# Expert masks by byte and broadcast transfer, a predicated copy per expert, and the roundings moved between three engines

## The chip, the cores and the metric

The kernel runs on one core of one Trainium2 chip. The metric is the device time of one execution in microseconds (us). The kernel before takes 346.83 us, the median of three runs (346.38 to 347.06).

A core has a matrix engine (TensorE, PE in the profile, whose weight loads are listed apart as PEld), VectorE (DVE), ScalarE (ACT) and GpSimd (POOL) for elementwise work, and SyncE (SP), which only issues transfers here. Each engine works through its own instruction list in order. Engines wait for each other by semaphores. SBUF is the working memory of 128 partitions; the matrix engine writes into PSUM, eight banks of 2 KB per partition.

## The reference

Two layers of gated cross-attention and feed-forward over 448 tokens (8 batches of 56) of width 128, with a context of 8 x 1500 rows. The change lies in the feed-forward of the first layer, a mixture of eight experts in which each token uses exactly one:

```python
router_logits = x @ Wr                                  # 448 x 8
expert_idx = jnp.argmax(router_probs, axis=-1)
p_max = jnp.max(router_probs, axis=-1, keepdims=True)

def expert_mlp(w1, bb1, w2, bb2):
    h = jax.nn.gelu(x @ w1 + bb1, approximate=False)    # 448 x 512
    return h @ w2 + bb2                                 # 448 x 128
outs = jax.vmap(expert_mlp)(W1, b1, W2, b2)
onehot = jax.nn.one_hot(expert_idx, e, dtype=x.dtype)
next_states = jnp.einsum('te,etd->td', onehot, outs)
out = p_max * next_states
```

The kernel computes all eight experts for all tokens and then picks.

## The kernel before, in words

The program has four stretches: the first attention (to about 215 us of the span), the experts (to about 273 us), the second attention, and the quantised feed-forward. Only the second is touched. There the order of the work is written out by hand, engine by engine, in plain loops.

Activations lie transposed: 128 features (or a quarter of the 512 hidden ones) in the partitions and 448 tokens along the row. An expert has four hidden quarters, so there are 32 units n = 4e + c. `up(n)` makes the hidden quarter n in PSUM bank n % 4, `down(n)` adds its share to the expert's output in bank 4 + e % 2. PE issues up(n), then down(n - 4): LAG is 4 units.

Each product is made to near fp32 precision from three matmuls of a fast format (`f32r`): a value is split into a rounded high part and the rest, and hi x hi, hi x lo and lo x hi are summed. The parts are called `w1_hi`, `w1_lo`, `w2_hi`, `w2_lo` for the weights (in the trace `w_hi`, `w_lo`), `h_hi`, `h_lo` for the hidden units, and `x_hi`, `x_lo` for the input (in the trace `q_hi`, `q_lo`, whose memory they use). So a unit costs PE three matmuls of 448 columns up and three down.

What each engine does per unit and per expert before the change:

- ACT reads bank n % 4 through Gelu, twice for three units in four: once into `h_hi`, which rounds (L1041), once into `h_f` in full (L1044). For n % 4 = 0 it writes only `h_f`, and DVE rounds it (L1327).
- DVE makes `h_lo` = `h_f` - `h_hi` (L1331, `split_hidden`). `down(n)` waits for it (`h_parts`). `h_f` has four buffers, `h_hi` and `h_lo` five.
- The weights of experts 0 to 2 are split ahead of the stretch. For e = 3 to 7 DVE rounds w1 (L1277), POOL rounds w2 (L1623), and POOL makes both low parts (L1625). Three buffers are used in turn: w1 of expert e may be split once all ups of e - 3 are done, w2 once all downs of e - 3 are.
- The choice: `rt` holds the one-hot choice by token, four transposes bring it to `bank[7]` as 8 x 448, ACT copies it to `chosen_T` (L1050). For each expert, PE spreads row e over 128 partitions by a matmul with one column of `pick` repeated (L726) into bank 6 or 7, ACT copies that to `chosen_sb` (L1033, `copy_mask`), DVE multiplies the expert's output by it (L1351) and adds it to `y_T` (L1354; `y_T` is `q_f` in the trace). `y_T` starts from the chosen second biases, a matmul of `b2` with `chosen_T` (L750) that DVE copies over (L1362). The product and sum are `mix(e)`, which DVE does behind `h_lo` of unit 4e + 8. `down` of expert e waits for `mix` of e - 2, since they share a bank.
- At the end four transposes turn `y_T` back to tokens (L382), and DVE adds them to `x_tok` (L1393).

## Time and profile before

The profiled execution took 346.34 us, its span is 344.40 us, and its mean granted PE clock is 0.997 of full speed.

| engine | busy us | share of span | instructions |
|---|---|---|---|
| PE | 317.4 | 92% | 3366 |
| PE weight load | 254.9 | 74% | 3366 |
| DVE | 234.1 | 68% | 441 |
| ACT | 216.3 | 63% | 339 |
| POOL | 125.5 | 36% | 133 |

The share over the whole program says little about the experts, since each stretch has its own limit; the rows below are taken from that stretch. A busy PE is not a PE at its best pace: matmuls overlap, one of 448 columns is listed as 0.37 us long, and the next one starts well before it ends. The pace is read from start to start.

### The profile page before, as it was taken

The page shows a single profiled execution, that of the slowest core. Times are in us where ns is not written, and L with a number is a line of the kernel's source. Part 1 is how long each engine was busy: PE and PEld are TensorE (multiplying, and loading weights), DVE is VectorE, ACT ScalarE, POOL GpSimd, SP SyncE. Part 2 cuts the span into 40 slices and gives each one's busy share as a digit, 9 for nine tenths or more (in the row PEclk, how much of TensorE's full clock was granted, in tenths as well). Part 3 has the DMA queues.
Part 4 walks back from the last instruction along what each step waited for, and adds up shares of the span by engine and source line. Part 5 has one row for each costly group of instructions (what it writes and reads, how often), then busy time and mean ns, then how long its engine had stood idle before and what let it go on. Part 6 is the DMA issues. An engine that isn't in the chain of part 4 may idle for free.

```text
span 344.4 us, 8347 instructions
## 1 busy us (share of the span) xinstructions
PE 317.4 (92%) x3366; PEld 254.9 (74%) x3366; DVE 234.1 (68%) x441; ACT 216.3 (63%) x339; POOL 125.5 (36%) x133
## 2 busy tenths in 40 slices
PE   7797999999999999999999988899988888998994
PEld 6466878878887887888877866878776755667883
DVE  6678667758857858677488282379999835434964
ACT  3544777577567676775665387778767655344564
POOL 6798647239355262262300073026453010001100
PEclk9999999999999999999999999999999999999998
DMA  7199926949739669389385492910000000000001
GB/s 233 46 224 240 255 77 159 252 90 226 210 111 221 142 160 235 80 191 229 99 202 128 155 282 80 253 34 2 1 0 0 2 0 2 0 3 3 0 2 27
DMA packets 15242, 40.10 MB, mean 116 GB/s; under 512 B 3978, under 2 KB 8202, under 8 KB 15204
## 3 DMA queue, kind: packets, MB, share of 16 engines
q1 hardware_dynamic: 13588, 35.16, 41.3%
q0 software_dynamic: 1328, 4.00, 4.8%
q8 instruction: 27, 0.44, 0.6%
q10 hardware_dynamic: 288, 0.41, 0.4%
q14 instruction: 11, 0.09, 0.1%
HBM read 18.13 MB, written 0.23 MB: 53 GB/s over the span
## 4 chain that ended last, share of the span: by engine, by line
PE 65%; DVE 21%; ACT 6%; issue 4%; POOL 2%; DVEq 0%; ACTq 0%; POOLq 0%
PE bank L428 11%; PE bank L505 10%; PE banks L481 9%; DVE rowmax L1246 8%; PE bank L415 5%; PE bank L404 5%; PE banks L776 2%; DVE h_lo L1331 2%; ACT probs L984 2%; PE bank L878 2%; PE bank L730 2%; PE bank L409 1%; PE bank L436 1%; PE banks L404 1%; PE bank L731 1%
## 5 line engine op out<-in xcount | busy, mean ns | idle before, releaser
L1246 DVE TENSOR_REDUCE rowmax<-bank 128x1 f32<-128x500 f32 x168 | 108.8, 676 | 26.0 <-PE bank L505 24.1
L984 ACT ACTIVATE probs<-banks 125x896 f32<-125x896 f32 x96 | 85.0, 917 | 34.6 <-PE bank L428 21.4
L505 PE MATMUL bank<-k_hi,qd_hi 128*128 128x500 f32 x168 | 69.6, 451 | 5.8 <-DVE rowmax L1246 2.5
L481 PE MATMUL banks<-q_st,k_st 97*125 97x224 f32 x384 | 59.3, 283 | 1.4 <-ACT probs L984 1.0
L481 PEld LDWEIGHTS banks<-q_st,k_st 97*125 97x125 f32 x384 | 52.5, 188 | 9.0 <-ACT probs L984 4.3
L505 PEld LDWEIGHTS bank<-k_hi,qd_hi 128*128 128x128 f32 x168 | 29.6, 189 | 19.0 <-DVE rowmax L1246 11.9
L428 PE MATMUL bank<-probs,v_aug 125*18 125x112 f32 x1536 | 41.5, 260 | 1.0 <-ACT probs L984 1.0
L428 PEld LDWEIGHTS bank<-probs,v_aug 125*18 125x18 f32 x1536 | 35.4, 98 | 8.7 <-ACT probs L984 5.8
L1562 POOL CAST k_hi<-k_f 128x500 fp32r<-128x500 f32 x21 | 12.6, 602 | 71.7 <-ACT k_f L916 66.7
L1625 POOL TENSOR_TENSOR w_lo<-w_sb,w_hi 128x512 fp32r<-128x512 f32 x16 | 22.6, 1427 | 28.9 <-DVE w_hi L1277 28.5
L1549 POOL TENSOR_TENSOR k_lo<-k_f,k_hi 128x500 fp32r<-128x500 f32 x24 | 30.0, 1254 | 4.2 <-ACT k_f L916 1.1
L1331 DVE TENSOR_TENSOR h_lo<-h_f,h_hi 128x448 fp32r<-128x448 f32 x32 | 27.6, 885 | 2.7 <-ACT h_f L1044 2.1
L415 PEld LDWEIGHTS bank<-early,ctx_T 128*125 128x125 f32 x168 | 21.1, 186 | 2.1 <-ACT v_aug L933 1.3
L1041 ACT ACTIVATE h_hi<-banks,late 128x448 fp32r<-128x448 f32 x24 | 15.3, 636 | 11.4 <-PE banks L710 10.8
L415 PE MATMUL bank<-early,ctx_T 128*125 128x128 f32 x168 | 22.1, 274 | 0.0
L1044 ACT ACTIVATE h_f<-banks,late 128x448 f32<-128x448 f32 x32 | 20.2, 630 | 0.3 <-PE banks L710 0.3
L933 ACT ACTIVATE v_aug<-bank 125x512 f32<-125x512 f32 x21 | 12.7, 603 | 9.5 <-PE bank L415 9.5
L404 PE MATMUL bank<-ctx_T,early 128*128 128x500 f32 x36 | 18.4, 593 | 0.0
L924 ACT ACTIVATE ctx_T<-bank 128x500 f32<-128x500 f32 x18 | 10.6, 591 | 11.4 <-PE bank L409 11.4
L1209 DVE COPY o_cur<-bank 128x224 f32<-128x224 f32 x8 | 3.1, 392 | 20.0 <-PE bank L428 20.0
L916 ACT ACTIVATE k_f<-bank,early 128x500 f32<-128x500 f32 x18 | 12.2, 678 | 6.7 <-PE bank L404 6.7
L730 PE MATMUL bank<-h_hi,w_hi 128*128 128x448 f32 x32 | 13.1, 410 | 2.2 <-DVE chosen_y L1351 2.2
(254 smaller groups left out, 550.1 us busy)
## 6 DMA issues: line engine op xcount, KB each, us to landing
k_st<-k_hi SPq DMA_DIRECT2D x64, 187.5 KB, 4.9
ctx_nat<-ctx_in SPq DMA_DIRECT2D x9, 672.0 KB
k_st<-k_lo SPq DMA_DIRECT2D x28, 187.5 KB, 5.8
ctx<-ctx_in SPq DMA_DIRECT2D x6, 672.0 KB
w_sb<-w_in POOLq DMA_DIRECT2D x4, 512.0 KB, 8.0
q_st<-qd_hi SPq DMA_DIRECT2D x64, 28.0 KB, 1.9
late<-late_in POOLq DMA_DIRECT2D x1, 861.5 KB, 8.6
q_st<-qd_lo SPq DMA_DIRECT2D x28, 28.0 KB, 2.1
```

The source lines that it names most:

```text
L404: mm(m[:, 0:CH], ea("wk"), ctx_T[:, n % 2, CH * j:CH * j + CH], start=True, stop=True).then_inc(sem("k_mm"), 1)
L415: last = mm(m[0:KT, D * i:D * i + D], ctx_T[:, n % 2, KT * t:KT * t + KT], ea("wv"), start=True, stop=True)
L428: last = mm(bank[OBANK][32 * j:32 * j + VW, at:at + VC], v_aug[0:KT, b % 2, t, g, :], probs[0:KT, (NT * b + t) % RING, VC * g:VC * g + VC] ...
L481: last = mm(bank[2 * (t % 2) + g // 2][0:KT, GC * (g % 2):GC * (g % 2) + GC], k_st[par][0:97, g, KT * t:KT * t + KT], q_st[0:97, par, GC * ...
L505: mm(bank[row_bank(b, u)][:, 0:CH], qd_hi[:, o, 128 * c:128 * c + 128], k_hi[:, o, CH * m:CH * m + CH], start=True, stop=True).then_inc(se ...
L730: mm(bk, hi, h_hi[:, n % (LAG + 1), :], start=(c == 0), stop=False)
L984: A(probs[0:KT, (NT * b + t) % RING, :].rearrange("p (a c) -> p a c", a=2), ps_all[0:KT, 2 * (t % 2):2 * (t % 2) + 2, 0:2 * GC], ACT.Exp). ...
L1044: A(h_f[:, n % 4, :], bank[n % 4][:, 0:NTOK], ACT.Gelu, bias=b1).then_inc(sem("gelu_done"), 1)
L1246: V.tensor_reduce(rowmax[:, NCH * c + m:NCH * c + m + 1], bank[row_bank(b, u)][:, 0:CH], AX.X, ALU.max)\
L1331: V.tensor_tensor(h_lo[:, n % (LAG + 1), :], h_f[:, n % 4, :], h_hi[:, n % (LAG + 1), :].bitcast(fp32), ALU.subtract)\
L1549: G.tensor_tensor(k_lo[:, n % 2, at], k_f[:, n % 2, at], k_hi[:, n % 2, at].bitcast(fp32), ALU.subtract)\
L1625: G.tensor_tensor(lo[:, e % 3, :], w, hi[:, e % 3, :].bitcast(fp32), ALU.subtract).then_inc(sem(name), 1)
```

## The change

Masks. ACT copies the 8 x 448 one-hot choice to `chosen_8` as bytes (before it writes `chosen_T`), and SP issues eight transfers, each of which reads one row of 448 bytes and writes it to 128 partitions, one buffer and one semaphore `mask{e}` per expert. The mask matmuls, `pick`, the mask copies on ACT and their waits go.

Mix. DVE's product and sum become one `copy_predicated`: where the byte is not zero, the expert's output is copied from PSUM into `y_T`. The start of `y_T` from the biases goes. The second biases are added at the end instead, on PE: four products of `chosen_T` with `b2` open the four token blocks of the bank, and the four transposes of `y_T` become four products with the identity that add to them (`experts_to_tokens`).

Roundings. ACT writes both `h_hi` and `h_f` for all 32 units. DVE rounds no hidden unit. POOL rounds w1 as well as w2 for experts 3 to 7, so DVE rounds no weight in the stretch.

```diff
-        def act_rounds(n):
-
-            return n % 4 != 0
-
         def dve_rounds(name, e):
 
-            return name == "w1_parts" or e < 3
+            return e < 3
...
+            sp.wait_ge(sem("chosen_8"), 1)
+            for e in range(E):
+                sp.dma_start(chosen_sb[:, e % MASKS, :], chosen_8[e:e + 1, :].unsqueeze(1).to_broadcast([1, 128, NTOK]))\
+                    .then_inc(sem(f"mask{e}"), 16)
...
+            def experts_to_tokens():
+
+                pe.wait_ge(sem("chosen_T"), 1)
                 for k in range(NTT):
-                    last = tp(bank[MBANK][0:TT, D * k:D * k + D], src[:, TT * k:TT * k + TT], ident)
-                last.then_inc(sem(f"{name}_yT"), 1)
+                    mm(bank[MBANK][0:TT, D * k:D * k + D], chosen_T[:, TT * k:TT * k + TT].bitcast(fp32), la("b2")[0:E, :],
+                       start=(k == 0), stop=False, skip_group_check=True)
+                pe.wait_ge(sem("moe_y"), 1)
+                for k in range(NTT):
+                    last = mm(bank[MBANK][0:TT, D * k:D * k + D], y_T[:, TT * k:TT * k + TT], ident, start=False, stop=True,
+                              skip_group_check=True)
+                last.then_inc(sem("moe_yT"), 1)
...
                     if e >= 2:
-                        pe.wait_ge(sem("mul_done"), e - 1)
-                if c == 2:
-                    if e >= 2:
-                        pe.wait_ge(sem("chosen_sb"), e - 1)
-
-                    mm(bank[6 + e % 2][:, 0:NTOK], pick[:, e:e + 1].to_broadcast([E, 128]), chosen_T[:, :],
-                       start=True, stop=True).then_inc(sem("chosen_mm"), 1)
+                        pe.wait_ge(sem("mix_done"), e - 1)
...
-                if act_rounds(n):
-                    if n > LAG:
-                        act.wait_ge(sem("down_mm"), n - LAG)
-                    A(h_hi[:, n % (LAG + 1), :], bank[n % 4][:, 0:NTOK], ACT.Gelu, bias=b1).then_inc(sem("h_hi"), 1)
+                if n > LAG:
+                    act.wait_ge(sem("down_mm"), n - LAG)
+                A(h_hi[:, n % (LAG + 1), :], bank[n % 4][:, 0:NTOK], ACT.Gelu, bias=b1).then_inc(sem("h_hi"), 1)
...
                     act.wait_ge(sem("chosen_tp"), 1)
+                    A(chosen_8[:, :], bank[7][0:E, 0:NTOK], ACT.Copy).then_inc(sem("chosen_8"), 1)
                     A(chosen_T[:, :], bank[7][0:E, 0:NTOK], ACT.Copy).then_inc(sem("chosen_T"), 1)
...
                 dve.wait_ge(sem("down_mm"), FC * (e + 1))
-                dve.wait_ge(sem("chosen_sb"), e + 1)
-                V.tensor_tensor(chosen_y, bank[4 + e % 2][:, 0:NTOK], chosen_sb[:, e % 2, :], ALU.mult)\
-                    .then_inc(sem("mul_done"), 1)
-                dve.wait_ge(sem("mul_done"), e + 1)
-                last = V.tensor_tensor(y_T[:, :], y_T[:, :], chosen_y, ALU.add)
+                dve.wait_ge(sem(f"mask{e}"), 16)
+                V.copy_predicated(y_T[:, :], chosen_sb[:, e % MASKS, :], bank[4 + e % 2][:, 0:NTOK])\
+                    .then_inc(sem("moe_y" if e == E - 1 else "mix_done"), 1)
```

Three places show how the lists of instructions move. The first is DVE in the middle of the stretch: the work of one expert, from one `mix` (whose output is `q_f`) to the next. Before:

```order
L1354 TENSOR_TENSOR q_f<-q_f,chosen_y 128x448 [waits mul_done]
L1331 TENSOR_TENSOR h_lo<-h_f,h_hi 128x448 [waits gelu_done,h_hi,dve_chain]
L1277 CAST w_hi<-w_sb 128x512 [waits up_mm]
L1331 TENSOR_TENSOR h_lo<-h_f,h_hi 128x448 [waits gelu_done,h_hi] x2
L1327 CAST h_hi<-h_f 128x448 [waits gelu_done,down_mm]
L1331 TENSOR_TENSOR h_lo<-h_f,h_hi 128x448 [waits dve_chain]
L1351 TENSOR_TENSOR chosen_y<-bank,chosen_sb 128x448 [waits chosen_sb,down_mm]
```

The same piece of DVE now:

```order
L1326 COPY_PREDICATED q_f<-chosen_sb,bank 128x448 [waits mask1,down_mm]
L1310 TENSOR_TENSOR h_lo<-h_f,h_hi 128x448 [waits gelu_done,h_hi,mix_done]
L1310 TENSOR_TENSOR h_lo<-h_f,h_hi 128x448 [waits gelu_done,h_hi] x3
L1326 COPY_PREDICATED q_f<-chosen_sb,bank 128x448 [waits mask2,down_mm]
```

Eight instructions per expert have become five. The second place is POOL behind the split of expert 2, where the weights of experts 3 and 4 are split (`w_sb` is the loaded weight). Before:

```order
L1625 TENSOR_TENSOR w_lo<-w_sb,w_hi 128x512 [waits w1_parts_hi,up_mm]
L1623 CAST w_hi<-w_sb 128x512 [waits down_mm]
L1625 TENSOR_TENSOR w_lo<-w_sb,w_hi 128x512 [waits w2_parts_hi]
L1625 TENSOR_TENSOR w_lo<-w_sb,w_hi 128x512 [waits w1_parts_hi,up_mm]
L1623 CAST w_hi<-w_sb 128x512 [waits down_mm]
L1625 TENSOR_TENSOR w_lo<-w_sb,w_hi 128x512 [waits w2_parts_hi]
```

POOL now:

```order
L1590 CAST w_hi<-w_sb 128x512 [waits up_mm]
L1592 TENSOR_TENSOR w_lo<-w_sb,w_hi 128x512 [waits w1_parts_hi]
L1590 CAST w_hi<-w_sb 128x512 [waits down_mm]
L1592 TENSOR_TENSOR w_lo<-w_sb,w_hi 128x512 [waits w2_parts_hi]
L1590 CAST w_hi<-w_sb 128x512 [waits up_mm]
L1592 TENSOR_TENSOR w_lo<-w_sb,w_hi 128x512 [waits w1_parts_hi]
```

Three instructions per expert have become four, and the first no longer waits for DVE. The third place is the end of the stretch on PE. Before:

```order
L726 MATMUL bank<-chosen_T,pick 128x448 [waits chosen_sb,h_parts]
L730 MATMUL bank<-h_hi,w_hi 128x448
L731 MATMUL bank<-h_lo,w_hi 128x448
L732 MATMUL bank<-h_hi,w_lo 128x448
L730 MATMUL bank<-h_hi,w_hi 128x448 [waits h_parts]
L731 MATMUL bank<-h_lo,w_hi 128x448
L732 MATMUL bank<-h_hi,w_lo 128x448
L382 MATMUL bank<-early,q_f 112x128 [waits moe_y]
L382 MATMUL bank<-early,q_f 112x128 x3
```

PE now, from the last `down` on (`late` holds `b2`, `early` the identity):

```order
L728 MATMUL bank<-h_hi,w_hi 128x448 [waits h_parts]
L729 MATMUL bank<-h_lo,w_hi 128x448
L730 MATMUL bank<-h_hi,w_lo 128x448
L383 MATMUL bank<-late,chosen_T 112x128 [waits chosen_T]
L383 MATMUL bank<-late,chosen_T 112x128 x3
L387 MATMUL bank<-early,q_f 112x128 [waits moe_y]
L387 MATMUL bank<-early,q_f 112x128 x3
```

The mask matmul of the last expert is gone, and four products with `b2` stand between the last `down` and the wait for `y_T`.

## Rows read from the trace of the kernel before

**Rows 1.** Busy time by window: the whole stretch, then one expert's period:

```profile
225.00:271.00 46.00, 43.76 (x193) 34.23 (x191) 42.23 (x59) 34.25 (x62) 18.86 (x15) 1.00 0.01 2
249.40:256.10 6.70, 5.76 (x25) 4.45 (x25) 6.60 (x9) 5.06 (x10) 3.81 (x3) 1.00 0.00 0
```

**Rows 2.** Who waited for whom, 225 to 271 us (total, times, longest):

```profile
PEld bank L730 <- DVE h_lo L1331: 3.9, 7, 1.3
PE bank L730 <- DVE chosen_y L1351: 2.2, 3, 1.0
```

**Rows 3.** Timeline of DVE, one expert's period (start us, us, what):

```profile
249.97 0.62 DVE L1331 TENSOR_TENSOR h_lo<-h_f,h_hi 128x448 fp32r<-128x448 f32 x1
250.52 0.42 DVE L1277 CAST w_hi<-w_sb 128x512 fp32r<-128x512 f32 x1
250.85 2.24 DVE L1331 TENSOR_TENSOR h_lo<-h_f,h_hi 128x448 fp32r<-128x448 f32 x2
253.02 0.80 DVE L1327 CAST h_hi<-h_f 128x448 fp32r<-128x448 f32 x1
253.85 1.60 DVE L1331 TENSOR_TENSOR h_lo<-h_f,h_hi 128x448 fp32r<-128x448 f32 x1
255.38 0.61 DVE L1351 TENSOR_TENSOR chosen_y<-bank,chosen_sb 128x448 f32<-128x448 f32 x1
256.02 0.62 DVE L1354 TENSOR_TENSOR q_f<-q_f,chosen_y 128x448 f32<-128x448 f32 x1
```

**Rows 4.** Timeline of POOL, the same period:

```profile
251.08 1.53 POOL L1625 TENSOR_TENSOR w_lo<-w_sb,w_hi 128x512 fp32r<-128x512 f32 x1 [2.82 <-DVE w_hi L1277]
252.56 1.00 POOL L1623 CAST w_hi<-w_sb 128x512 fp32r<-128x512 f32 x1
253.65 1.32 POOL L1625 TENSOR_TENSOR w_lo<-w_sb,w_hi 128x512 fp32r<-128x512 f32 x1
```

**Rows 5.** Timeline of DVE, four subtractions and a rounding while POOL is idle:

```profile
224.59 0.39 DVE L1327 CAST h_hi<-h_f 128x448 fp32r<-128x448 f32 x1
225.00 2.23 DVE L1331 TENSOR_TENSOR h_lo<-h_f,h_hi 128x448 fp32r<-128x448 f32 x4
```

**Rows 6.** Timeline of PE: first unit, pace, bias product, mask product, last down, transposes:

```profile
225.04 0.45 PE L708 MATMUL banks<-q_hi,w_hi 128*128 128x448 f32 x1
...
227.09 1.01 PE L750 MATMUL bank<-chosen_T,late 8*128 8x448 f32 x2
...
251.77 0.37 PE L710 MATMUL banks<-q_hi,w_lo 128*128 128x448 f32 x1
...
252.46 0.47 PE L730 MATMUL bank<-h_hi,w_hi 128*128 128x448 f32 x1
...
267.64 0.36 PE L732 MATMUL bank<-h_hi,w_lo 128*128 128x448 f32 x1
268.86 0.37 PE L732 MATMUL bank<-h_hi,w_lo 128*128 128x448 f32 x1
...
270.68 0.37 PE L732 MATMUL bank<-h_hi,w_lo 128*128 128x448 f32 x1
272.48 0.65 PE L382 MATMUL bank<-early,q_f 128*112 128x128 f32 x4 [1.43 <-DVE q_f L1354]
```

**Rows 7.** Timeline of PE, four plain fp32 products of 128 columns:

```profile
103.30 1.03 PE L415 MATMUL bank<-early,ctx_T 128*125 128x128 f32 x8
```

**Rows 8.** Timeline of ACT, with no wait between the instructions:

```profile
225.13 0.64 ACT L1041 ACTIVATE h_hi<-banks,late 128x448 fp32r<-128x448 f32 x1
225.65 0.65 ACT L1044 ACTIVATE h_f<-banks,late 128x448 f32<-128x448 f32 x1
226.16 0.52 ACT L1050 ACTIVATE chosen_T<-bank 8x448 fp32r<-8x448 f32 x1
```

**Rows 9.** Transfers: KB each, us to landing; the queue's packets, MB, busy share:

```profile
k_st<-k_hi SPq DMA_DIRECT2D x64, 187.5 KB, 4.9
...
q1 hardware_dynamic: 13588, 35.16, 41.3%
```

More of the change, by code:

```diff
@@ L104, in flamingo_kernel @@
         chosen_T = sb("chosen_T", [E, NTOK], f32r)
-        pick = sb("pick", [E, E], f32r)
         den1 = sb("den1", [128, 2, 3])
@@ L747, in _ @@
                     up(n)
[L748 to L751 removed]
                 if n >= LAG:
                     down(n - LAG)
[L754 removed]
+            experts_to_tokens()
             ctx_transposes(12, 22)
```

47 lines of the change are left out of this document (8 added, 39 removed).

## The prediction, as it was put on record before the run

> **What bounds the kernel now.** I read the busy time by window first, then who waited for whom, then the timelines of DVE, POOL, PE and ACT over one expert.
>
> The experts' stretch on PE runs from the first matmul of unit 4 at 225.04 to the start of the last one of the last `down` at 270.68 [rows 6]: 45.64 us. It holds 28 ups and 32 downs of three matmuls, 180 in all. Their pace without a wait: six steps from 267.64 to 268.86, 0.203 us each [rows 6]. 179 steps of 0.203 are 36.4 us. So 9.2 us of the stretch are something else. The clock stands at full speed (1.00) and the DMA share is 0.01 throughout [rows 1], so neither the clock nor a load takes part.
>
> Part of the 9.2 us is PE's own work. From the last matmul of an up to the next down with a mask product between, 251.77 to 252.46, is 0.69 us [rows 6], 0.49 more than a step; eight of them are 3.9 us. The bias product takes 1.01 us. That makes 4.9 us; the other 4.3 us are waits. PE and its weight loads wait for `h_lo` and for the masked product [rows 2], both DVE's.
>
> DVE is busy 6.60 of 6.70 us in a period, PE only 5.76 [rows 1]. So DVE's list sets the period. Start to start in [rows 3] it is: subtraction 0.55, rounding of w1 0.33, two subtractions 2.17, rounding of h 0.83, subtraction 1.53, product 0.64, sum 0.66, together 6.7. Alone the same list would be shorter. Four subtractions with POOL idle take 2.23 us [rows 5], so a step of 0.54 (2.23 less the last one's 0.62, over three), and a rounding 0.39. The pair in [rows 3] takes 2.24 where 1.16 is due (1.08 lost), the rounding 0.80 for 0.39 (0.41 lost), the last subtraction 1.60 for 0.62 (0.98 lost). Each falls on a POOL instruction of [rows 4]: the last subtraction starts 0.20 us after POOL's at 253.65, and ends at 255.45, 0.48 us behind POOL's end at 254.97. That is not a share of bandwidth: one holds and the other waits, then runs in its own time. DVE's own work is thus 4.2 us a period and 2.5 us are POOL's.
>
> **The change part by part.**
>
> PE's own work. The eight mask products and the bias product go from the stretch: 4.9 us, on PE and therefore on the path as soon as PE is the bound. With all waits gone too, the stretch has its floor of 36.4 us, a gain of 9.2 us.
>
> DVE per expert. Out go the rounding of w1 (0.33), the rounding of h (0.4), the product (0.64) and the sum (0.66); in comes one copy under a mask. Nothing in the trace is one. The nearest row is the product that it replaces, 0.61 us, which also reads the bank and the mask and writes 448 columns [rows 3]; from above I take a sum's and a product's time together, 1.3 us; a gain below the product's time I exclude, since it reads the same 448 columns of PSUM. I take 0.65 with its wait. DVE's own work becomes 4 x 0.54 + 0.65 = 2.8 us per expert, against PE's 24 steps of 0.203 = 4.9 us.
>
> POOL per expert (3 to 7). Two roundings and two subtractions instead of one and two. How long POOL holds DVE up was read above: about 1.03 per subtraction and 0.41 per rounding, 2.9 us per expert. From the other side, POOL's own time in [rows 4] once DVE's instruction has ended: the subtraction of 251.08 can begin behind DVE's at about 251.4 and ends at 252.61, 1.2 us; the rounding begins behind DVE's at about 253.1 and ends at 253.56, 0.5 us: 3.4 us per expert. While POOL works, DVE and POOL together need 2.8 + 2.9 = 5.7 us per expert (6.2 if the copy too has to wait its turn, with the 3.4), and PE asks for 4.9.
>
> Does that reach PE? It falls short by 0.8 us per expert over five experts, 4.0 us. Against it stands the lead of four units. A unit is 1.22 us of PE. From the start of up(n) it takes 0.78 to the end of its third matmul (two steps and 0.37), two Gelus of 0.52 and 0.65 [rows 8], and a subtraction of 0.62: 2.6 us. down(n) starts 4.5 units, 5.5 us, behind up(n). So `h_lo` can be 2.9 us late at no cost, and of the 4.0 us some 1.1 us remain on PE. I take 1.4, since ACT begins with a small debt (it makes four roundings and `chosen_8` more by unit 8, five times about 0.5 us, while PE loses its bias product). Bounds: 0, if one POOL instruction per expert hides behind the copy, and 4.0, if the copy too must take turns: (6.2 - 4.9) x 5 = 6.5 less 2.9 is 3.6, plus as much debt.
>
> POOL's own dates hold. It may start w1 of expert 3 at the end of up(3), just before 225.04, where it now waits for DVE's rounding each time (the 2.82 in [rows 4]). With one DVE instruction between each two of its own, a matrix takes 1.7 + 2 x 0.54 = 2.8 us; w2 of expert 3 waits for down(3), four units of 1.22 behind 225.04, near 230, and ten matrices less one from there end near 255. PE wants w1 of expert 7 at 225 + 6 x 4.9 = 254.4 and w2 of it at 259.3: w1 of 7 ends near 253.
>
> ACT. Two Gelus for every unit. With no wait between them they start 0.52 and 0.51 us apart [rows 8], so a unit costs about 1.05 us against PE's 1.22, and the mask copies (eight at a like price) go. Hidden, by 0.17 us per unit; if the 0.64 of one instruction were the pace, 1.28 would be 0.06 more than PE's, 32 x 0.06 = 1.9 us.
>
> Masks. `chosen_8` is written first near 226.2, where `chosen_T` is now [rows 8], and with ACT's debt by 227. The context loads ahead of it on SP's queue are through (DMA share 0.01, [rows 1]). A mask is 128 rows of 448 bytes, 56 KB; a stacking transfer of 187.5 KB lands in 4.9 us [rows 9]. The first mask should land by 232. DVE comes to the first copy behind `h_lo` of unit 8, whose up ends near 225.04 + 4.9 + 0.8 = 230.7: near 232 to 233. Each later one is wanted 4.9 us later. Cost nothing. POOL and PE do not wait for masks.
>
> The end. Now: last matmul starts at 270.68, product, sum, transposes from 272.48 for 0.65 us, to 273.13 [rows 6]. Then: the sum goes (0.64). An fp32 product is two matmuls: four products of 128 columns are 8 matmuls in 1.03 us [rows 7], 0.11 a step. Those with `b2` run behind the last down while DVE copies, and the last four products end 1.03 + 0.1 us behind the copy: 270.68 + 0.46 + 0.65 + 1.1 = 272.9. A gain of 0.2 us. Behind that nothing changes and all moves up.
>
> Sum: 9.2 + 0.2 - 1.4 = 8.0 us. The profiled execution of 346.34 us would become 338.3; the median of the runs shown is 0.49 us above it, 346.83. Small waits that the sums leave out (a semaphore between PE and DVE at each down that is only just in time) go against it; I give 0.2 for them. Predicted: 346.83 - 7.8 = 339.0.
>
> Here a rule of the Trainium skill bears on the copy. The trace shows that a subtraction with two inputs in SBUF waits for POOL's instruction to end [rows 3, 4]. The page "SBUF — State Buffer", section "SBUF: two separate sides", says that DVE and GpSimd share one pair of ports under an exclusive lock, which a DVE instruction takes when it has two SBUF inputs or runs in a two-port mode. By that rule the trace agrees for the subtractions, and the copy, whose data lie in PSUM and only whose mask lies in SBUF, would take no lock: the lower bound of the port's cost, 0, becomes likelier and the sum would be 9.4 less 0 to 1. If the old `y_T` counted as a second SBUF input, it would be the upper one.
>
> **The rivals.**
>
> A, the port is the bound. POOL with four instructions per expert holds DVE, and the copy takes turns as well. For it: DVE lost 2.5 us of each period to three POOL instructions [rows 3, 4]. Against it: DVE gives up 1.4 us per expert of its own. Price 3.6 to 4 us on PE plus 0.5 if the copy is slower than the product: 9.4 - 4.5 = 4.9, 341.9 us.
>
> B, ACT is the bound at 1.28 us per unit. For it: the listed length of a Gelu. Against it: starts 0.52 apart. 1.9 us instead of part of the 1.4: 339.6 us. It lies within the forecast's range.
>
> C, slower. All eight masks read single rows of one partition each. If their packets went one after another instead of over 16 engines, DVE, which works in order, would stand in front of the first copy, and with it `h_lo` and PE. The queue's packets took 0.413 x 16 x 344.4 / 13588 = 0.167 us each [rows 9]; 1024 of them in a row are 171 us, on 16 engines 10.7 us. In a row, the last mask lands near 227 + 171 = 398 where the last product was at 271: 127 us slower, some 474 us. The change begins to lose where the masks take over 43 us, four times the spread figure. Against it: the stacking transfers read 32 partitions and are not slow, but none reads one partition.
>
> For C a page has a milder form. "SBUF — State Buffer", section "Door 1: The DMA port swizzle", gives 16 DMA ports, each of four partitions and the four 32 above; rows 0 to 3 would then read through one port, and by its 27 GB/s a port (435 over 16) a mask takes about 2.1 us, an estimate by that page. That is under the 4.9 us between two copies. No row here shows it.
>
> D, the change doesn't do what it says: the bound was never DVE, or what is gained is given back later. Against it: the stretch behind starts with work that only waits for this one, and its loads have landed. Within 0.2% of 346.8.
>
> **How the numbers follow.** Forecast 0.66 (337.4 to 340.3, with B in it), A 0.24 (340.3 to 342.6), a part of the gain lost in a way not named 0.03, D 0.03, C 0.04. Lowest: 346.83 - 9.4 = 337.4, and 0.2 for the runs' spread, 337.2. Highest: A's 341.9 with the same spread on its longer side, 342.5. About 0.9 lies between. A measurement of this kernel tells about 0.2% (0.7 us) from no change. Faster: 0.66 + 0.24 + 0.03 = 0.93; same: 0.03; slower: 0.04.
>
> **What would show it.** PE from unit 4 to the last down in 36.4 to 38.5 us, at full clock. DVE's list: 4 subtractions and a copy per expert, the copy 0.6 to 0.7 us long also while POOL is busy (A: lengthened like a subtraction). POOL nearly without a gap from 230 to 255. PE's waits on `h_lo` near the middle and small, none at the end. ACT waiting for up at almost each unit. The first copy waiting for nothing but `down`. The prediction is wrong if PE waits for `w_lo` of POOL, if a copy waits for its mask, or if ACT runs without idle time.

## The result, and the profile after

The changed kernel takes 337.63 us, the median of four runs (337.32 to 337.87); the kernel before took 346.94 beside it (346.38 to 348.21). The ratio is 0.9726, with a 95% interval of 0.9698 to 0.9755: 9.3 us less. The prediction said 339.0 us, 337.2 to 342.5.

The page of the changed kernel, engines and clock (busy us, share of the span, instructions; then PE's granted clock, in tenths, in 40 slices of the span):

```profile
span 336.0 us, 8327 instructions
PE 314.0 (93%) x3368; PEld 257.5 (77%) x3368; DVE 225.5 (67%) x419; ACT 217.1 (65%) x340; POOL 131.0 (39%) x137
PEclk9999999999999999999999999999999999999997
```

PE is busy for 3.4 us less and the span is 8.4 us shorter, so most of what went was not listed as work. The experts' stretch shows where. Busy time by window in the changed kernel, first the stretch (first matmul of unit 4 to the start of the last one of the last `down`), then a copy to the next:

```profile
225.28:262.00 36.72, 36.72 (x182) 33.61 (x180) 34.17 (x39) 35.27 (x63) 24.42 (x20) 1.00 0.32 15
244.47:249.66 5.19, 5.19 (x27) 4.77 (x26) 5.16 (x6) 4.86 (x10) 5.03 (x5) 1.00 0.10 11
```

The stretch was 45.64 us [rows 6] and is 36.72: 8.92 less. PE is busy in all of it, at full clock. 179 steps in 36.72 us are 0.205 each, the pace without a wait [rows 6]. So all 8.9 us of waits and of PE's other work are gone. Ahead of the stretch and behind it nothing moved by more than 0.3 us (it starts at 225.28, was 225.04; from its end to the span's end 74.00 us, were 73.72).

Who waited for whom in that time, in the changed kernel (total, times, longest):

```profile
POOL w_hi L1590 <- PE banks L716: 5.2, 1, 5.2
POOL w_hi L1590 <- PE bank L730: 2.9, 1, 2.9
DVE h_lo L1310 <- ACT h_f L1031: 2.0, 4, 0.6
```

POOL and DVE wait for PE and ACT, and both lines of [rows 2] are gone. PE waits for nobody. DVE over one expert and a bit (start us, us, what):

```profile
239.28 0.66 DVE L1326 COPY_PREDICATED q_f<-chosen_sb,bank 128x448 f32<-128x448 uint8 x1
239.97 4.57 DVE L1310 TENSOR_TENSOR h_lo<-h_f,h_hi 128x448 fp32r<-128x448 f32 x4
244.47 0.66 DVE L1326 COPY_PREDICATED q_f<-chosen_sb,bank 128x448 f32<-128x448 uint8 x1
245.16 4.58 DVE L1310 TENSOR_TENSOR h_lo<-h_f,h_hi 128x448 fp32r<-128x448 f32 x4
249.66 0.66 DVE L1326 COPY_PREDICATED q_f<-chosen_sb,bank 128x448 f32<-128x448 uint8 x1
```

and POOL beside it:

```profile
243.06 1.01 POOL L1590 CAST w_hi<-w_sb 128x512 fp32r<-128x512 f32 x1
244.15 1.56 POOL L1592 TENSOR_TENSOR w_lo<-w_sb,w_hi 128x512 fp32r<-128x512 f32 x1
245.66 1.01 POOL L1590 CAST w_hi<-w_sb 128x512 fp32r<-128x512 f32 x1
```

The period of DVE is 5.19 us (6.70 in [rows 3]). Four subtractions take 4.57 us, twice their time with POOL idle [rows 5], while the copy at 244.47 takes 0.66 us in the middle of POOL's subtraction of 244.15. The period is still 0.29 us over the 4.90 that PE needs for 24 steps, so DVE falls behind until POOL ends, at 253.5.

How near that comes to PE is read where PE takes over a bank. `down` of unit 4e + 8 writes into the bank that the copy of expert e has just read, and waits for it. Its first matmul for e = 1, 2 and 3 in the changed kernel:

```profile
240.68 0.36 PE L728 MATMUL bank<-h_hi,w_hi 128*128 128x448 f32 x1
...
245.59 0.36 PE L728 MATMUL bank<-h_hi,w_hi 128*128 128x448 f32 x1
...
250.50 0.42 PE L728 MATMUL bank<-h_hi,w_hi 128*128 128x448 f32 x1
```

The copies end at 239.94, 245.13 and 250.32, so PE comes 0.74, 0.46 and 0.18 us behind them (1.02 for e = 0: 234.75 and 235.77). Where PE does stand at this wait, in the kernel before, it starts 0.14 us behind the end of the product, which is at 255.99 [rows 3]:

```profile
256.13 0.44 PE L730 MATMUL bank<-h_hi,w_hi 128*128 128x448 f32 x1 [0.95 <-DVE chosen_y L1351]
```

So of a lead of 0.9 us at the first copy, less than 0.05 us was left at the fourth. That PE waits for nobody is true, but by almost nothing. In the traces of e9 to e12 the 0.18 us are 0.17 to 0.21.

Also to be read here: of the eight copies, which start at 234.1 to 262.5, none waits for a mask. The transfers ended near 245.5 (below).

### The profile page after: what moved, and what is told of

Its sections match the earlier page's. It is cut to its first block, busy times and chain, and to the rows that moved or that the text cites. A ratio compares the mean times of both kernels' runs of the same rounds, so it can differ in the third digit from the quotient of the medians.

```text
span 336.0 us, 8327 instructions
## 1 busy us (share of the span) xinstructions
PE 314.0 (93%) x3368; PEld 257.5 (77%) x3368; DVE 225.5 (67%) x419; ACT 217.1 (65%) x340; POOL 131.0 (39%) x137
## 4 chain that ended last, share of the span: by engine, by line
PE 70%; DVE 17%; ACT 6%; issue 3%; POOL 2%; DMA 1%; DVEq 0%; ACTq 0%; POOLq 0%
PE bank L434 12%; PE bank L511 10%; PE banks L487 9%; DVE rowmax L1231 8%; PE bank L421 5%; PE bank L410 5%; PE banks L770 2%; PE bank L729 2%; PE bank L728 2%; PE bank L730 2%; PE banks L714 2%; PE banks L715 2%; PE banks L716 2%; ACT probs L978 2%; PE bank L872 2%
## 5 line engine op out<-in xcount | busy, mean ns | idle before, releaser
L1592 POOL TENSOR_TENSOR w_lo<-w_sb,w_hi 128x512 fp32r<-128x512 f32 x16 | 23.7, 1491 | 28.5 <-DVE w_hi L1262 27.7
L1310 DVE TENSOR_TENSOR h_lo<-h_f,h_hi 128x448 fp32r<-128x448 f32 x32 | 30.6, 1001 | 2.3 <-ACT h_f L1031 2.0
L1028 ACT ACTIVATE h_hi<-banks,late 128x448 fp32r<-128x448 f32 x32 | 20.3, 633 | 1.7 <-PE banks L716 0.3
L1510 POOL TENSOR_TENSOR qd_hi<-q_hi,early 128x896 fp32r<-128x896 f32 x8 | 13.6, 1695 | 2.8 <-DVE q_lo L1190 2.8
```

The source lines that it names most:

```text
L1028: A(h_hi[:, n % (LAG + 1), :], bank[n % 4][:, 0:NTOK], ACT.Gelu, bias=b1).then_inc(sem("h_hi"), 1)
L1310: V.tensor_tensor(h_lo[:, n % (LAG + 1), :], h_f[:, n % 4, :], h_hi[:, n % (LAG + 1), :].bitcast(fp32), ALU.subtract)\
L1592: G.tensor_tensor(lo[:, e % 3, :], w, hi[:, e % 3, :].bitcast(fp32), ALU.subtract).then_inc(sem(name), 1)
```

## The experiments

The total of each run carries what happens in the first attention, in which none of these kernels differs. So I compare the *stretch*, read from each run's trace by the same two instructions, and name the median beside it. Verdicts on a mechanism rest on the stretch, which comes from one trace per kernel. Each ratio is to the kernel before, run beside that kernel; its median lay between 346.8 and 347.8 us, so medians of different lines may differ by up to 1 us for that reason alone.

| kernel | stretch us | median us (runs) | ratio to before beside it, 95% |
|---|---|---|---|
| before | 45.64 | 346.94 (4) | |
| changed | 36.72 | 337.63 (4) | 0.9698 to 0.9755 |
| changed again (e11) | 36.74 | 337.97 (6) | 0.9702 to 0.9774 |
| + mask products on PE (e1) | 41.51 | 342.89 (4) | 0.9871 to 0.9914 |
| roundings moved only (e2) | 43.94 | 346.71 (10) | 0.9975 to 1.0017 |
| masks and mix only (e3) | 41.11 | 342.76 (4) | 0.9855 to 0.9933 |
| copy from SBUF (e4) | 40.24 | 341.23 (4) | 0.9823 to 0.9870 |
| DVE rounds h (e5) | 40.65 | 342.23 (4) | 0.9816 to 0.9887 |
| DVE rounds w1 (e6) | 36.69 | 339.83 (4) | 0.9728 to 0.9842 |
| POOL has more (e7) | 39.36 | 340.37 (4) | 0.9767 to 0.9846 |
| three transfers per mask (e8) | 46.65 | 359.27 (4) | 1.0317 to 1.0380 |
| masks in halves (e9) | 36.73 | 338.74 (4) | 0.9708 to 0.9777 |
| token blocks apart (e10) | 36.72 | 337.69 (5) | 0.9684 to 0.9740 |
| masks by DRAM (e12) | 36.71 | 338.27 (4) | 0.9696 to 0.9773 |

**e1: what PE's own mask products cost.** The changed kernel, with the eight products of a mask put back on PE; nobody reads them.

```diff
+                if c == 2:
...
+                    mm(bank[6][:, 0:NTOK], pick[:, e:e + 1].to_broadcast([E, 128]), chosen_T[:, :], start=True, stop=True)
```

> The changed kernel with the eight mask products put back on PE, one per expert behind up(4e+6), into a bank that nobody reads. Theory (PE is the bound of the experts' stretch, nothing else is near): each costs 0.49 us as in rows 6, 8 x 0.49 = 3.9 us, so 337.6 + 3.9 = 341.5 us. Rival (DVE and POOL together are as near as PE, so an idle product is partly hidden under them): under 2 us, 338 to 339.6 us.

Timeline of PE around one of them:

```profile
234.30 0.37 PE L717 MATMUL banks<-q_hi,w_lo 128*128 128x448 f32 x1
234.59 0.47 PE L731 MATMUL bank<-chosen_T,pick 8*128 8x448 f32 x1
234.99 0.47 PE L734 MATMUL bank<-h_hi,w_hi 128*128 128x448 f32 x1
235.31 0.36 PE L735 MATMUL bank<-h_lo,w_hi 128*128 128x448 f32 x1
```

From 234.30 to 235.31 three starts apart are 1.01 us, where two steps of 0.205 would be 0.41: 0.60 more per product. Eight are 4.8 us, and the stretch is 41.51 - 36.72 = 4.79 longer. It all comes through to the end, since PE has no slack left. The prediction had read 0.49: it stopped at the start of the next matmul and missed that this one, too, holds up its follower by 0.11.

**e2 and e3: one half of the change each.** e2 is the kernel before with only the roundings moved; e3 is the changed kernel with the roundings as before.

```diff
 (e2, to the kernel before)
-            return n % 4 != 0
+            return True
-            return name == "w1_parts" or e < 3
+            return e < 3
```

> The kernel before with the roundings alone moved: ACT writes all 32 h_hi, POOL rounds w1 of experts 3 to 7; masks, product, sum and bias as before. DVE then has 4 x 0.54 + 0.64 + 0.66 = 3.46 us of its own per expert and up to 2.9 us held up by POOL, 6.36 against 6.7 before; PE needs 4.87 + 0.49 = 5.36. Theory (the port of DVE and POOL is the limit as long as the sum of the masks stands): (6.7 - 6.36) x 5 = 1.7 us and some tenths more, 344 to 345.5 us. Rival (the roundings are what DVE lacked, the masks hardly matter): stalls of 4.3 us go, 342 to 343 us. Other rival (POOL's fourth instruction costs as much as DVE saves): 346.5 to 347.5 us.

> The changed kernel with the roundings as before: DVE rounds each fourth h_hi and w1 of experts 3 to 7, ACT writes 24 h_hi, POOL rounds only w2. DVE has 4 x 0.54 + 0.39 + 0.33 + 0.66 = 3.54 us of its own and 2.5 us held up by POOL: 6.0 us per expert against PE's 4.9. Theory: over five experts 5.6 us short, less 2.9 of lead, 2.7 us on PE: 337.6 + 2.7 = 340.3 us. Rival (the copy beside POOL's instruction hides one of its waits, as in the changed kernel's trace, so 5.5 us per expert): 3.2 less 2.9, 338 us. Rival 2 (the masks give nothing by themselves): 346 us.

e2 takes 1.7 us off the stretch, e3 4.5 us, together 6.2; both at once take 8.9. Each half alone leaves another bound standing, which is where the 2.7 us more would come from. DVE in e3, mix to mix (copies also at 240.51):

```profile
246.61 0.64 DVE L1341 COPY_PREDICATED q_f<-chosen_sb,bank 128x448 f32<-128x448 uint8 x1
247.28 0.62 DVE L1321 TENSOR_TENSOR h_lo<-h_f,h_hi 128x448 fp32r<-128x448 f32 x1
247.82 0.42 DVE L1267 CAST w_hi<-w_sb 128x512 fp32r<-128x512 f32 x1
248.16 2.25 DVE L1321 TENSOR_TENSOR h_lo<-h_f,h_hi 128x448 fp32r<-128x448 f32 x2
250.33 0.80 DVE L1317 CAST h_hi<-h_f 128x448 fp32r<-128x448 f32 x1
251.16 1.61 DVE L1321 TENSOR_TENSOR h_lo<-h_f,h_hi 128x448 fp32r<-128x448 f32 x1
252.70 0.64 DVE L1341 COPY_PREDICATED q_f<-chosen_sb,bank 128x448 f32<-128x448 uint8 x1
```

This is the list of [rows 3] less one instruction, and its period is 6.09 us. PE's weight loads wait for `h_lo` (5.0 us in all), but its matmuls start late only four times, each time behind the copy:

```profile
247.39 0.44 PE L732 MATMUL bank<-h_hi,w_hi 128*128 128x448 f32 x1 [0.95 <-DVE q_f L1341]
```

These four starts make up all of the 4.4 us that e3 has over the changed kernel (41.11 and 36.72). Expected were 2.7, by a lead of 2.9 us at `h_lo`; at the copy, where PE really waits, the lead is under 1 us (above). In e2 the period is 6.92 us (products at 242.18 and 249.10): DVE has lost two roundings, but POOL now has four instructions per expert, and the subtractions wait for them. And PE still has its own mask products.

In the total, e2 shows nothing (0.9975 to 1.0017, ten runs of 345.3 to 347.7). The 1.7 us of the stretch are seen in one trace only, and there the stretch starts 0.8 us later and what is behind it takes 0.6 us longer than in the kernel before, neither of which the edit touches. That the roundings alone are worth 1.7 us to this kernel is therefore not shown, nor how exactly the halves add up; that the roundings are worth 4.4 behind the masks (e3 against the changed kernel) is.

**e5 and e6: which of the two roundings.** The changed kernel, with DVE rounding each fourth hidden unit (e5) or w1 of experts 3 to 7 (e6) again.

```diff
 (e5)
+            return n % 4 != 0
 (e6)
-            return e < 3
+            return name == "w1_parts" or e < 3
```

> The changed kernel with one rounding given back: DVE rounds h_hi of each fourth unit, ACT writes only 24. The changed kernel's stretch on PE is 36.72 us with no wait, though DVE needs 5.19 us per expert while POOL works, against PE's 4.90: it falls 0.3 us behind per expert and eats part of its lead. Theory (the lead is nearly used, and every DVE instruction with the shared port also buys one more POOL wait): one more rounding is 0.4 us plus up to 0.5 of waiting, so 5.6 to 6.1 us per expert over five experts, 3.5 to 6 us short, less 2.9 of lead: stretch 37.5 to 40 us, 338.4 to 340.7 us. Rival (ACT's rounding was a free choice, the lead covers it): 36.7 us and 337.6 us.

> The changed kernel with the other rounding given back: DVE rounds w1 of experts 3 to 7 again, POOL only w2. DVE gains 0.33 us of work per expert and loses one POOL instruction (0.4 to 0.5 us) that held it up. Theory (what counts is the sum of both engines on the port, 5.2 us per expert either way): stretch 36.7 to 37.5 us, 337.6 to 338.4 us; moving this rounding was worth next to nothing. Rival (DVE's own list is what counts, since POOL had slack): 5.5 us per expert, 3 us short less 2.9, and POOL's split of w1 late because it waits for DVE's turn: 38.5 to 40 us, 339.5 to 341 us. The runs with masks only took 41.1 us with both roundings on DVE, so this run and the one before it should share the 4.4 us between them.

e5 costs 3.9 us of the stretch (40.65, more than the 37.5 to 40 expected: the lead of 2.9 us that was counted on was not there, and PE starts late three times behind the copy, at 242.66, 248.54 and 254.42, and between these behind `h_lo`), e6 nothing (36.69). DVE's periods are 5.87 us in e5 (copies at 241.87, 247.74, 253.62) and 5.10 in e6 (245.93, 251.03). Two lines of DVE in e5 tell why:

```profile
248.43 3.22 DVE L1321 TENSOR_TENSOR h_lo<-h_f,h_hi 128x448 fp32r<-128x448 f32 x3
251.57 1.48 DVE L1317 CAST h_hi<-h_f 128x448 fp32r<-128x448 f32 x1
```

A rounding of 0.39 us [rows 5] takes 1.48 beside a subtraction of POOL that runs from 251.25 to 252.80: it waits its turn like any other. Rounding w1 costs DVE a like instruction, but takes one from POOL as well (POOL then waits 0.96 us for it per expert), so the two engines together have no more to do. Rounding h takes nothing from POOL. With h rounded by ACT, the move of the w1 rounding to POOL is worth nothing measurable. It even costs room: in e6 DVE's period is 0.1 us shorter, and at the tightest of these waits for the copy, for e = 4, PE still comes 0.64 us behind it, where the changed kernel has 0.18 at its own. Without the other rounding the move is worth 0.5 us (e3 against e5, 41.11 and 40.65).

The median of e6 is 2 us above that of the changed kernel, with a stretch that is the same. The kernel before, beside it, was 0.9 us slower too, and in the trace of e6 the stretch starts at 227.31 instead of 225.28, which comes from the first attention (last section).

**e4: does the copy take its turn?** The changed kernel, but the copy under the mask takes its data from an SBUF tile (the input `x_T`) instead of PSUM. The experts' outputs are thus left out of the result.

```diff
-                V.copy_predicated(y_T[:, :], chosen_sb[:, e % MASKS, :], bank[4 + e % 2][:, 0:NTOK])\
+                V.copy_predicated(y_T[:, :], chosen_sb[:, e % MASKS, :], x_T[:, :])\
```

> The changed kernel, but the copy under the mask takes its data from an SBUF tile (x_T) and not from the expert's bank, so that it has two SBUF inputs; the experts' outputs are left out of the result. In the changed kernel the copy takes 0.66 us right beside a running POOL subtraction. Theory (the port of DVE and POOL is taken by instructions with two SBUF inputs, and the mask alone does not count): the copies next to a POOL instruction now take 1 to 2 us, like the subtractions, and DVE's period while POOL works grows from 5.2 to 5.8 us or more; PE then has waits, 338 to 341 us. Rival (a copy under a mask never waits for POOL): 0.66 us each and 337.6 us.

One copy of e4 with POOL waiting, one with POOL at work, then the instruction of POOL that was running:

```profile
246.33 0.66 DVE L1326 COPY_PREDICATED q_f<-chosen_sb,x_T 128x448 f32<-128x448 uint8 x1
252.13 1.07 DVE L1326 COPY_PREDICATED q_f<-chosen_sb,x_T 128x448 f32<-128x448 uint8 x1
...
251.85 0.83 POOL L1590 CAST w_hi<-w_sb 128x512 fp32r<-128x512 f32 x1
```

The copy from SBUF costs the same 0.66 us alone, but 1.07 beside POOL, and ends 0.5 us behind POOL's instruction. So do the two others that meet POOL: the first copy takes 1.77 us and also ends 0.5 us behind POOL's subtraction, the second 1.06. All eight copies of the changed kernel take 0.65 to 0.67, four of them beside POOL. DVE's period becomes 5.80 us and the stretch 3.5 us longer. So the copy's free passage is worth 3.5 us of the change. This is what the page "SBUF — State Buffer" of the Trainium skill, section "SBUF: two separate sides", says of the exclusive lock: two SBUF inputs take it, a PSUM input beside one SBUF input does not. The trace agrees, and shows what the page leaves open for this operation: the old content of the output does not count as a second SBUF input.

**e7: how much room POOL has.** The changed kernel, with each of POOL's ten roundings in the stretch done twice (the first into a spare tile).

```diff
+                    G.tensor_copy(extra, w)
```

> The changed kernel with one more rounding on POOL ahead of each matrix of experts 3 to 7, into a buffer that nobody reads: ten more instructions of 0.5 us on the port. In the changed kernel POOL takes 2.6 us per matrix and ends w1 of expert 7 at 250.9, where PE wants it at 254.6. Theory (POOL and DVE take turns): a matrix takes 2.6 + 0.5 + 0.54 = 3.6 us, w1 of expert 7 is the ninth and comes 8 us later, near 259, so PE waits 4 to 5 us for it and for those before: stretch 41 to 42 us, 342 to 343 us, with PE's waits put on w_lo. Rival (DVE is the one that suffers, POOL's dates have room): waits on h_lo and the copy, 338.5 to 341 us. Other rival (there is room for both): 337.6 us.

Two matmuls of PE in e7 (in brackets PE's idle time before them), and the instruction of POOL behind which the second one starts:

```profile
252.74 0.44 PE L715 MATMUL banks<-q_hi,w_hi 128*128 128x448 f32 x1 [0.67 <-ACT h_f L1032]
259.40 0.45 PE L715 MATMUL banks<-q_hi,w_hi 128*128 128x448 f32 x1 [1.50 <-POOL w_lo L1594]
...
257.74 1.51 POOL L1594 TENSOR_TENSOR w_lo<-w_sb,w_hi 128x512 fp32r<-128x512 f32 x1
```

POOL needs 3.1 to 3.5 us per matrix instead of 2.6, and PE stands at the first up of the last two experts until their w1 is split (the releaser named for the first is ACT; PE starts 0.15 us behind POOL's end each time). The stretch grows by 2.6 us, less than expected, since an added rounding costs 0.5 to 0.9 us and not always its full 1.0. So POOL, with 24 us of work in the stretch, is not far from a limit either: in the changed kernel w1 of expert 7 is ready at 250.9, and PE asks for it at 254.8 (254.4 in the prediction), 3.9 us later.

**e8, e9, e12: what bounds a mask, and how far off rival C was.** In e8 each mask is fetched three times (twice into spare tiles).

```diff
+                for i in range(2):
+                    sp.dma_start(spare[:, 2 * e + i, :], chosen_8[e:e + 1, :].unsqueeze(1).to_broadcast([1, 128, NTOK]))\
+                        .then_inc(sem("spare"), 16)
```

> The changed kernel with three transfers per mask instead of one: behind each mask two more of the same row go to spare memory. In the changed kernel the eight masks are moved from 227 to about 244.5 us at some 24 GB/s, 2.1 us each, all reading one partition. Theory (the rate of reading is the limit, and the first copy that waits for its mask decides): a mask every 6.3 us, the last lands at 231.4 + 7 x 6.3 = 275.5 instead of the 262.5 at which the last copy starts, so 13 us longer than the changed kernel, 350.6 us, slower than the kernel before. DVE's copies wait for transfers and PE for the copies. Rival (the time is a latency per transfer and they overlap): masks still land 2 us apart or less, 337.6 us.

The copies of e8, from the third on; in brackets DVE's idle time before them and what ended it:

```profile
246.18 0.67 DVE L1331 COPY_PREDICATED q_f<-chosen_sb,bank 128x448 f32<-128x448 uint8 x1 [1.69 <-DMA chosen_sb<-chosen]
253.69 0.65 DVE L1331 COPY_PREDICATED q_f<-chosen_sb,bank 128x448 f32<-128x448 uint8 x1 [2.53 <-DMA chosen_sb<-chosen]
...
274.43 0.65 DVE L1331 COPY_PREDICATED q_f<-chosen_sb,bank 128x448 f32<-128x448 uint8 x1 [4.69 <-DMA chosen_sb<-chosen]
281.56 0.65 DVE L1331 COPY_PREDICATED q_f<-chosen_sb,bank 128x448 f32<-128x448 uint8 x1 [6.47 <-DMA chosen_sb<-chosen]
```

Copies stand 7.1 us apart (35.38 over five), 2.4 us per transfer, and the kernel is 3.5% slower than before: 359.3 us, where 350.6 were expected. The stretch is only 9.9 us longer than in the changed kernel and the time 21.6 us, since the stretch ends with the last matmul at 271.87, while the last copy still waits for its mask. This is rival C's mechanism: DVE in front of a copy whose mask has not landed, and PE behind DVE. It begins at a mask every 4.9 us, and the change has one every 2.2. The last copy comes at 281.6 and not at the 275.5 expected, as a transfer takes 2.4 us where 2.1 was assumed. The loss has a second part, PE's clock. Busy time by window in e8 (PE, PEld, DVE, ACT, POOL, clock, DMA share, GB/s):

```profile
250.00:260.00 10.00, 7.66 (x31) 6.55 (x30) 4.05 (x7) 5.65 (x11) 2.03 (x3) 0.83 0.69 28
270.00:280.00 10.00, 3.29 (x16) 2.59 (x15) 0.65 (x1) 0.00 (x0) 0.00 (x0) 0.67 0.70 24
280.00:290.00 10.00, 7.73 (x44) 7.73 (x45) 5.21 (x22) 3.85 (x8) 1.80 (x3) 0.59 0.23 12
```

PE idles, its granted clock falls towards 0.5, the lower level of 1.2 GHz, and the work behind the stretch begins at that clock (0.59 from 280 to 290). The steps of PE show it too: behind a gap of 2.7 us at 254.5 its matmuls start 0.37 us apart instead of 0.205. From the last copy to the end of the span are 75.6 us, in the changed kernel 73.5.

What sets the 2.2 to 2.4 us? e9 fetches each mask in two halves of 224 bytes a row: the same bytes in twice the packets. e12 writes the eight rows to DRAM once, and the broadcasts read them there: the same 128 rows are written per mask, but none is read from an SBUF partition.

```diff
 (e12)
+            sp.dma_start(mask_dram, chosen_8[:, :]).then_inc(sem("mask_dram"), 16)
+            sp.wait_ge(sem("mask_dram"), 16)
             for e in range(E):
-                sp.dma_start(chosen_sb[:, e % MASKS, :], chosen_8[e:e + 1, :].unsqueeze(1).to_broadcast([1, 128, NTOK]))\
+                sp.dma_start(chosen_sb[:, e % MASKS, :], mask_dram[e:e + 1, :].to_broadcast([128, NTOK]))\
```

> Each mask is fetched by two transfers of 224 bytes a row in place of one of 448: the same bytes, twice the packets (2048 in place of 1024), and the copy waits for both. Theory (what bounds a mask is the rate at which one partition's bytes are read, about 24 GB/s in the windows of the changed kernel): still 2.1 to 2.4 us per mask, the eighth mask has landed by about 227 + 3 + 8 x 2.4, near 249, no copy waits, 337.6 us. Rival (what bounds it is the number of packets): 4.3 to 4.8 us per mask, so the transfers run on to about 262 to 266; the windows 228 to 260 show half the rate (12 GB/s), and the first copies or the last one begin to wait: up to 3 us on the stretch, 338 to 341 us.

> SP writes the 8 x 448 bytes once to DRAM, waits for it, and the eight broadcasts read their row from DRAM instead of one SBUF partition; they write the same 128 rows of 448 bytes. The write takes about 2 us (a transfer of 28 KB lands 2.3 us behind its issue), so the first mask is issued near 229.3 and should land by 234. Theory (the rate of 24 GB/s, 2.1 to 2.4 us per mask, is that of reading one SBUF partition): the windows of the masks show well over 24 GB/s, 56 KB in 1 us or less each, the DMA share is gone by 240; total 337.6 as in the changed kernel, if the first copy, wanted at 234.1, waits less than 1 us. Rival (the rate is that of 128 small rows written, whatever is read): again 23 to 25 GB/s and a share near 0.7, over by 229.5 + 8 x 2.4, near 248; the first copy waits up to 1 us, the later ones not; 337.6 to 338.2.

The same windows of the changed kernel:

```profile
232.00:236.00 4.00, 4.00 (x22) 3.67 (x21) 3.96 (x5) 3.87 (x9) 3.86 (x4) 1.00 0.70 24
240.00:244.00 4.00, 4.00 (x22) 3.66 (x21) 4.00 (x4) 3.80 (x8) 3.92 (x4) 1.00 0.68 23
244.00:248.00 4.00, 4.00 (x21) 3.68 (x20) 3.96 (x5) 3.80 (x7) 3.84 (x4) 1.00 0.19 16
```

of e9, halves:

```profile
232.00:236.00 4.00, 4.00 (x22) 3.66 (x21) 3.72 (x4) 4.00 (x9) 3.71 (x4) 1.00 0.57 21
248.00:252.00 4.00, 4.00 (x22) 3.60 (x20) 3.97 (x4) 3.80 (x8) 3.84 (x4) 1.00 0.14 8
```

and of e12, from DRAM:

```profile
232.00:236.00 4.00, 4.00 (x22) 3.66 (x21) 3.77 (x4) 4.00 (x9) 3.71 (x4) 1.00 0.36 102
236.00:240.00 4.00, 4.00 (x21) 3.69 (x20) 3.96 (x5) 3.81 (x7) 3.85 (x4) 1.00 0.00 1
```

Eight masks take from about 228.3 to 245.5 in the changed kernel, 17 us (2.15 each); 230 to 249 in e9, 19 us; 231 to 236 in e12, 5 us or 0.6 each. Twice the packets cost a tenth more time, not double: mainly bytes, not packets. And the same rows written go nearly four times as fast when each is not read out of a single SBUF partition. So the limit is the reading side, 24 to 27 GB/s. The page "SBUF — State Buffer" of the Trainium skill, section "Door 1: The DMA port swizzle", gives about 27 GB/s to a port; the trace agrees with that as the size. Whether it is the port or something narrower, such as one partition, no run here tells. The DMA share of 0.7 is to be read with care: it looks like engines at work, but the same 448 KB went with a share of 0.36 over four microseconds in e12, which suggests that most of those 0.7 are time in which a packet waited for its data.

For the time of the kernel all this is free room: the stretch is 36.71 to 36.73 us in all three.

**e10 and e11: a shorter end.** The changed kernel with the four token blocks of the end in two banks, so that DVE may add the first pair while PE makes the second; and the changed kernel once more beside it.

```diff
+                def block_at(k):
+                    return bank[MBANK - 1 + k // 2][0:TT, D * (k % 2):D * (k % 2) + D]
...
+                    if k % 2 == 1:
+                        last.then_inc(sem("moe_yT"), 1)
```

> The changed kernel with the four token blocks of the end in two banks (0 and 1 in one, 2 and 3 in the other), and a semaphore for each pair, so that DVE starts to add the first pair to x_tok while PE makes the second. Theory: the end of the stretch is a chain copy, products, additions; the four y products take 1.13 us, and DVE starts behind the first two, 0.4 to 0.55 us earlier, and its additions of blocks 0 and 1 lie beside the products of 2 and 3: 337.1 to 337.2 us against 337.6. Rival: what follows the additions hangs on the last block alone, which comes no sooner, and of four additions only two are taken off the end, 0.1 to 0.2 us each: 337.4, not told from the changed kernel. In the trace: DVE's last x_tok addition ends 0.3 to 0.5 us nearer to the last matmul of the last down than the changed kernel's, or it doesn't.

> The changed kernel again, beside the two others on the same chip. 337.6 us, within 0.3. Its stretch from the first matmul of unit 4 to the last one of the last down is 36.7 us as before; its start may move by 1 to 2 us with the first attention, in which the change does nothing, and the total with it. If the stretch itself wandered by more than 0.3 us, the differences between my other runs would have to be read with that.

DVE's additions to `x_tok` in the changed kernel (last `down` starts at 262.00):

```profile
264.59 1.12 DVE L1361 SCALAR_TENSOR_TENSOR x_tok<-bank,small,x_tok 112x128 f32<-112x128 f32 x4 [0.87 <-PE bank L387]
```

and in e10 (last `down` starts at 263.27):

```profile
265.42 1.13 DVE L1365 SCALAR_TENSOR_TENSOR x_tok<-bank,small,x_tok 112x128 f32<-112x128 f32 x4 [0.43 <-PE bank L390]
```

They start 2.15 us behind the last matmul instead of 2.59, and the product with `wqk` after the layer norm 8.50 instead of 8.93. The 0.43 us are there and reach the second attention. In the medians, 337.69 against 337.97, they can't be told from the spread (337.3 to 338.5 and 337.2 to 340.8). So e10 is a small gain by its trace and no proven one by its time.

## Why the prediction was right, and where it was off

By its own steps:

- *PE's floor*, 36.4 us: right (36.72, the step being 0.205 instead of 0.203).
- *9.2 us = 4.9 own and 4.3 waits*: the sum was right, the parts not. A mask product costs 0.60 us (e1) and the bias product by the same measure 1.1 (three starts from 226.80 to 228.34, less two steps), so PE's own part is 8 x 0.60 + 1.1 = 5.9, and the waits are 3.3. They were nearly all for the product of DVE that frees a bank (PE starts late at 249.43, 256.13 and 262.84); the weight loads' waits for `h_lo` in [rows 2] moved PE's starts by 0.05 us at a time. Since all of it went, the error had no effect on the time; in a change that takes only one part it would have.
- *DVE per expert*, 2.8 of its own and 2.9 of POOL's: measured 5.19 together, 0.5 less than 5.7. Of the subtractions each costs 1.14 us, so POOL's part is 4.57 - 4 x 0.54 = 2.4; the copy's 0.65 lies beside POOL's instruction and costs the alternation little. It is the prediction's lower bound ("if one POOL instruction per expert hides behind the copy") that came true, and its reason was the lock that e4 shows.
- *What remains on PE*, 1.4 us: this is the term that failed. It was 0, but not because a lead of 2.9 us had room. That lead was counted at `h_lo`, whereas PE's tightest wait is for the copy, which DVE does behind `h_lo` of the same unit. Of the 2.9 us, 1.3 were gone at unit 8 already (its `h_lo` ends at 234.17, `down` starts at 235.77), the copy takes 0.6 more and the handover 0.14, so 0.9 were left; three more periods of 5.19 used 0.84 of them. POOL stopped in time, with less than 0.05 us left: that the term came out as 0 and not as some tenths is luck. The predicted period of 5.7 would have cost 3 x 0.8 less 0.9 = 1.5 us, about the 1.4 forecast, though that had five periods against 2.9: two errors that cancel.
- *The sum*: in the traces the gain is 8.4 us (spans of 344.4 and 336.0), where the prediction's terms give 7.8. Its time was too long by the 1.4 and by the 0.2 for small waits, and too short by 0.3 for PE's pace and by 0.7 for what lies ahead of the stretch and behind it; that leaves 0.6 too long. The other 0.8 us between 339.0 and 337.6 lie between the profiled executions and the medians, and no mechanism is shown for them.
- *POOL's dates*: it works without a gap from 230.5 to 253.5, 2.6 us per matrix (2.8 predicted), and is done with w1 of expert 7 at 250.9 (near 253). By e7 the room was real, but not large.
- *ACT*: spacing 0.52 us, 35.3 busy of 36.7, never waited for by PE. Right, and rival B with it fell. Its debt at the start showed at DVE, which waited for it (0.41 us each ahead of 229.54 and 230.58) just before the first copy.
- *Masks*: cost nothing, right, and no copy waits; the sum for packets over 16 engines gave 10.7 us for all eight and they took 17. The milder form of rival C was the right size (2.1 us per mask, measured 2.15 to 2.4).
- *The end*: 0.2 us of gain predicted; from the last matmul to the first addition it is 2.59 us against 2.56 before, so none. The missing piece: 0.24 us pass between the end of the copy (263.11) and the first product with the identity (263.35), and 1.13 us of products follow it. The `b2` products at 262.30 are hidden, as predicted.
- *Rival A* (the copy takes turns as well) fell, and e4 shows that it would have come to 40.24 - 36.72 = 3.5 us on the stretch, 341.2 us in all, close to its 341.9. Had the copy read SBUF, a time in A's range would have been the result.

One thing the prediction did not ask is whether both halves of the change are needed. They are, but not all parts: masks and mix 4.5 us of the stretch, the rounding of h 3.9 to 4.4 more, the rounding of w1 nothing once that of h has moved (e3, e5, e6).

## What to carry to other kernels

Where two engines take turns at a port, count the instructions of both that need it, and ask of each new one whether it does: a masked copy with its data in PSUM took 0.66 us beside a busy POOL, the same copy from SBUF 1.07, and that difference was 3.5 us of the stretch. An engine that falls behind by a little per period costs nothing until the sum of the lag is larger than the lead, so compare the two before anything is put on the path. The lead has to be taken at every handover between the two engines, not at one of them: here it was 2.9 us by the count at `h_lo`, and 0.9 us at the copy that gives the bank back, of which 0.84 were used. Two halves of a change need not add (4.5 us for one in its trace, 1.7 for the other in a trace that the totals do not bear out, 8.9 together), since each alone can leave the other's bound standing.
